# Mixer A's selective scan: one scan over both channel halves per state, and one product by C per state

## The edit

A state's two halves lie side by side in all buffers, and one scan runs over 1024 columns. The decay of the first column of each half is zero (DVE writes these zeros once, and ACT's exponentials leave column 0 out), so that a half doesn't see the one ahead of it. In the second stretch of a sequence the carried state is multiplied by the first column's decay (`set_carry`) and added to the first column of B * du (`add_carry`). POOL multiplies both halves by C in one instruction. The buffers change with this: two pairs of decay banks, one bank for B, three whole states of h, of hc and of B * du. `times_b` runs two states ahead, and the gate of the stretch before stands behind n = 1 instead of n = 0.

```diff
-    DEPTH = 4
-    KEPT = DEPTH // FT
-    WAITING = 6
-    FEED = 6
+    DEPTH = 3
+    KEPT = 3
+    WAITING = 3
+    FEED = 3
+    AHEAD = 2
...
-    decayed_in = sb("b_u", [P, FEED, CH])
+    decayed_in = sb("b_u", [P, FEED, FT, CH])
...
-    Y, B, O, A = 0, 2, 4, 5
-    NA = 3
+    Y, B, O, A = 0, 2, 3, 4
+    NA = 2
...
+    EARLY = NST - 3
...  (PE: broadcast and accumulate)
-                if i >= 2:
-                    pe.wait_ge(bu_ready, i - 1)
-                nc.tensor.matmul(ps[:, B + i % 2, :], sel[:, n, :], rows[:, cols(g)], start=True, stop=True)\
+                if i:
+                    pe.wait_ge(bu_ready, i)
+                nc.tensor.matmul(ps[:, B, :], sel[:, n, :], rows[:, cols(g)], start=True, stop=True)\
...
-                    pe.wait_ge(hc_ready, s + 1)
-                    nc.tensor.matmul(ps[:, Y + f, :], k.eye[:, :], hc[:, s % WAITING, :],
+                    pe.wait_ge(hc_ready, m + 1)
+                    nc.tensor.matmul(ps[:, Y + f, :], k.eye[:, :], hc[:, m % WAITING, f, :],
...  (ACT: the decays)
-                    if m >= NA:
-                        act.wait_ge(scanned, m - NA + 1)
-                    nc.scalar.activation(ps[:, A + m % NA, :], delta[:, f, cols(g)], ACT.Exp, scale=neg_a[:, f, n:n + 1])\
-                        .then_inc(decay_ready, 1)
+                    if f == 0 and m // FT >= NA:
+                        act.wait_ge(scanned, m // FT - NA + 1)
+                    nc.scalar.activation(ps[:, A + m % (NA * FT), 1:CH], delta[:, f, g * CH + 1:(g + 1) * CH], ACT.Exp,
+                                         scale=neg_a[:, f, n:n + 1]).then_inc(decay_ready, 1)
+                    if s == 0 and g % 2:
+                        for i in range(FT):
+                            nc.scalar.activation(first_decay[:, i, :], neg_a[:, i, :], ACT.Exp,
+                                                 scale=delta[:, i, g * CH:g * CH + 1]).then_inc(first_decayed, 1)
...  (DVE)
+            def set_carry(g, first, end):
...
+                dve.wait_ge(first_decayed, (g // 2 + 1) * FT)
+                nc.vector.tensor_tensor(carried_in[:, :, first:end], first_decay[:, :, first:end], state[:, :, first:end],
+                                        ALU.mult).then_inc(carry_set, 1)
+
+            def add_carry(m):
+                g, n = divmod(m, NST)
+                if g % 2 == 0:
+                    return
+                fed_to(m)
+                dve.wait_ge(carry_set, g // 2 * 2 + (1 if n < EARLY else 2))
+                nc.vector.tensor_tensor(decayed_in[:, m % FEED, :, 0:1], decayed_in[:, m % FEED, :, 0:1],
+                                        carried_in[:, :, n:n + 1], ALU.add).then_inc(carry_added, 1)
...
-                initial = state[:, s:s + 1] if half else 0.0
-                nc.vector.tensor_tensor_scan(h[:, s % DEPTH, :], ps[:, A + m % NA, :], decayed_in[:, m % FEED, :],
-                                             initial, ALU.mult, ALU.add).then_inc(scanned, 1)
+                a = A + m % NA * FT
+                nc.vector.tensor_tensor_scan(h[:, m % DEPTH, :, :].rearrange("p f c -> p (f c)"),
+                                             ps[:, a:a + FT, :].rearrange("p f c -> p (f c)"),
+                                             decayed_in[:, m % FEED, :, :].rearrange("p f c -> p (f c)"),
+                                             0.0, ALU.mult, ALU.add).then_inc(scanned, 1)
...
-                if g and n == 0:
+                if g and n == 1:
                     gate(g - 1)
...
+            nc.vector.memset(ps[:, A:A + NA * FT, 0:1], 0.0).then_inc(edges_zero, 1)
...
-            times_b(0)
+            for m in range(AHEAD):
+                times_b(m)
+            dve.wait_ge(edges_zero, 1)
             for m in range(NST * NCH):
-                scan(FT * m)
+                g, n = divmod(m, NST)
+                scan(m)
                 if m + 1 < NST * NCH:
-                    times_b(m + 1)
-                scan(FT * m + 1)
-                between(*divmod(m, NST))
+                    add_carry(m + 1)
+                if m + AHEAD < NST * NCH:
+                    times_b(m + AHEAD)
+                if g % 2 == 0 and n == NST - 2:
+                    set_carry(g + 1, 0, EARLY)
+                if g % 2 and n == 1:
+                    set_carry(g, EARLY, NST)
+                between(g, n)
...  (POOL)
-                for s in range(STEPS):
-                    n, f = divmod(s, FT)
-                    m = g * STEPS + s
-                    if f == 0 and m // FT + 2 in BY_POOL:
-                        feed(m // FT + 2)
+                for n in range(NST):
+                    m = g * NST + n
+                    if m + 2 in BY_POOL:
+                        feed(m + 2)
                     pool.wait_ge(scanned, m + 1)
...
-                    nc.gpsimd.tensor_tensor(hc[:, m % WAITING, :], h[:, s % DEPTH, :], c_sb[:, i % RING, :], ALU.mult)\
+                    nc.gpsimd.tensor_tensor(hc[:, m % WAITING, :, :], h[:, m % DEPTH, :, :],
+                                            c_sb[:, m % RING, :].unsqueeze(1).to_broadcast([P, FT, CH]), ALU.mult)\
                         .then_inc(hc_ready, 1)
                     if g + 1 < NCH:
-                        if s == 24:
+                        if n == 12:
                             pool.wait_ge(log_done, g + 2)
                             pool.wait_ge(o_read, use(g, DT1) + 1)
                             nc.gpsimd.tensor_tensor(both(delta, g + 1), both(delta, g + 1), both(du, g + 1), ALU.add)\
                                 .then_inc(delta_ready, 1)
-                        if s == 26:
+                        if n == 13:
                             pool.wait_ge(delta_ready, g + 2)
                             nc.gpsimd.tensor_tensor(both(du, g + 1), both(delta, g + 1), both(u, g + 1), ALU.mult)\
                                 .then_inc(du_ready, 1)
...
-                    if s % 6 == 1:
+                    if n % 3 == 0:
                         next(shared, None)
```

More of the change, by code:

```diff
@@ L305, in mixer_a_stage @@
     c_rows = nc.dram_tensor("c_rows", (2 * NST, T), F32, kind="Internal").ap()
-    decayed_in = sb("b_u", [P, FEED, CH])
+    decayed_in = sb("b_u", [P, FEED, FT, CH])
     b_sb = sb("b_sb", [P, 2, CH])
-    h = sb("h", [P, DEPTH, CH])
-    hc = sb("hc", [P, WAITING, CH])
+    h = sb("h", [P, DEPTH, FT, CH])
+    hc = sb("hc", [P, WAITING, FT, CH])
     c_sb = sb("c_sb", [P, RING, CH])
-    state = sb("state", [P, STEPS])
-    Y, B, O, A = 0, 2, 4, 5
-    NA = 3
+    state, carried_in, first_decay = [sb(n, [P, FT, NST]) for n in ("state", "carry", "first_decay")]
+    Y, B, O, A = 0, 2, 3, 4
+    NA = 2
     w_loaded, taps_loaded, pad_zero, folded, taps_ready, skip_ready, sel_set, a_ready, first_ready, first_read, o_ready, \
@@ L317, in mixer_a_stage @@
         z_ready, b_ready, rows_stored, decay_ready, bu_ready, scanned, hc_ready, y_added, yz_ready, \
-        x_folded, z_first, next_log, next_rstd, next_normed = [sem(n) for n in (
+        edges_zero, first_decayed, carry_set, carry_added, x_folded, z_first, next_log, next_rstd, next_normed = [sem(n) for n in (
             "w_loaded taps_loaded pad_zero folded taps_ready skip_ready sel_set a_ready first_ready first_read o_ready "
@@ L321, in mixer_a_stage @@
             "z_ready b_ready rows_stored decay_ready bu_ready scanned hc_ready y_added yz_ready "
-            "x_folded z_first next_log next_rstd next_normed").split()]
+            "edges_zero first_decayed carry_set carry_added x_folded z_first next_log next_rstd next_normed").split()]
     c_loaded = [sem(f"c_loaded{i}") for i in range(RING)]
@@ L337, in use, with kept @@
         return sum(len(v) for v in USES[:g]) + USES[g].index(what)
+    EARLY = NST - 3
+    def kept(m):
+        return m // (2 * NST) * NST + m % NST
     with stage, nc.Block() as block:
@@ L351, in save @@
             def save(m):
[L352 to L355, removed]
+                n = m % NST
+                sp.wait_ge(scanned, m + 1)
+                sp.dma_start(state[:, :, n:n + 1], h[:, m % DEPTH, :, CH - 1:CH],
+                             allow_slow_non_contiguous=True).then_inc(saved[kept(m) % KEPT], 16)
             for g in range(NCH):
@@ L363, in _ @@
                     if m >= RING:
-                        sp.wait_ge(hc_ready, (m - RING + 1) * FT)
+                        sp.wait_ge(hc_ready, m - RING + 1)
                     sp.dma_start(c_sb[:, m % RING, :], c_rows[NST + n:NST + n + 1, cols(g)].partition_broadcast(P))\
@@ L473, in accumulate @@
                 for f in range(FT):
-                    s = m * FT + f
                     if n == 0:
@@ L672, in times_b, with fed_to @@
                     dve.wait_ge(du_ready, g + 1)
[L673 to L677, removed]
-                    .then_inc(bu_ready, 1)
[L680 to L685, removed]
+                if m >= FEED:
+                    dve.wait_ge(scanned, m - FEED + 1)
```

(56 more changed lines are left out.)

## The program it belongs to

```python
def _selective_scan(u, delta, A, Bm, Cm, Dv):
    def step(h, inp):
        d_t, b_t, c_t, u_t = inp
        dA = jnp.exp(d_t[..., None] * A)
        dBu = d_t[..., None] * b_t[:, None, :] * u_t[..., None]
        h = dA * h + dBu
        y_t = jnp.einsum('bdn,bn->bd', h, c_t)
        return (h, y_t)
    h0 = jnp.zeros((u.shape[0], D_INNER, D_STATE), u.dtype)
    _, ys = lax.scan(step, h0, xs)
    return jnp.swapaxes(ys, 0, 1) + u * Dv
...
u = jax.nn.silu(xc)
dt, Bm, Cm = jnp.split(u @ x_proj_w.T, [DT_RANK, DT_RANK + D_STATE], axis=-1)
delta = jax.nn.softplus(dt @ dt_proj_w.T + dt_proj_b)
y = _selective_scan(u, delta, -jnp.exp(A_log), Bm, Cm, D) * jax.nn.silu(z)
out = y @ out_proj_w.T
```

## The kernel as it stood

| | us |
|---|---|
| median of 3 runs (1038.24 to 1041.28) | 1040.74 |
| the profiled execution's own time | 1040.51 |
| its span in the profile | 1038.4 |
| busy from 37 to 91 us (stretch g = 0): PE, DVE, ACT, POOL | 46.32, 53.00, 32.59, 45.63 of 54 |
| busy from 91 to 145 us (g = 1) | 51.82, 51.93, 30.53, 48.18 of 54 |
| busy from 145 to 199 us (g = 2) | 51.89, 51.74, 32.64, 46.96 of 54 |
| busy from 199 to 252 us (g = 3) | 46.12, 52.22, 29.40, 52.08 of 53 |

### One profiled run, no edit

The page is one execution under the profiler, slowest core; times in us unless marked ns, Lnnn a source line. Parts: engine busy times, 40 slices in busy tenths (PEclk is TensorE's granted clock), DMA queues, the critical chain, the costliest instruction groups (busy, mean ns, idle before and its releaser), DMA issues. The chain is left out here.

```text
span 1038.4 us, 16149 instructions
## 1 busy us (share of the span) xinstructions
PE 961.5 (93%) x4715; PEld 681.9 (66%) x4715; DVE 742.6 (72%) x1211; ACT 568.8 (55%) x1045; POOL 598.8 (58%) x467
## 2 busy tenths in 40 slices
PE   6888999898899999799999868988999999999998
PEld 2323333333566899799997426666656899999996
DVE  3899999999497566466666786776588666566665
ACT  6664655655433555355555677675733455555554
POOL 2589897999503864696523548530212855696522
PEclk9999999998999999899999989998999999999999
DMA  4223222352602142122103000000512022322104
GB/s 150 64 74 81 82 74 78 90 119 72 195 22 69 26 137 84 32 70 69 37 22 110 23 0 1 2 1 0 179 38 68 19 87 83 78 70 81 39 22 127
DMA packets 69103, 69.44 MB, mean 67 GB/s; under 512 B 14936, under 2 KB 51552, under 8 KB 69024
## 3 DMA queue, kind: packets, MB, share of 16 engines
q1 hardware_dynamic: 64032, 58.18, 19.4%
q0 software_dynamic: 4992, 10.23, 3.8%
HBM read 57.74 MB, written 10.62 MB: 66 GB/s over the span
## 5 line engine op out<-in xcount | busy, mean ns | idle before, releaser
L796 POOL TENSOR_TENSOR a_hc<-a_h,a_c_sb 128x512 f32<-128x512 f32 x128 | 159.5, 1270 | 26.6 <-DVE a_h L696 26.5
L481 PE MATMUL ps<-a_hc,eye 128*128 128x512 f32 x256 | 134.0, 638 | 10.8 <-POOL a_hc L796 10.1
L613 ACT ACTIVATE ps<-a_delta,a_neg_a 128x512 f32<-128x512 f32 x128 | 87.1, 689 | 76.1 <-DVE a_h L696 74.5
L481 PEld LDWEIGHTS ps<-a_hc,eye 128*128 128x128 f32 x256 | 45.2, 195 | 78.4 <-POOL a_hc L796 41.5
L1050 POOL DMA_INDIRECT g_rows<-xn_rows,g_source x39 | 37.1, 952 | 77.5 <-DVE g_source L1668 41.2
L1050 POOL DMA_INDIRECT f_rows<-xn_rows,f_source x39 | 37.2, 955 | 76.6 <-DVE f_source L1668 39.7
L696 DVE TENSOR_TENSOR_SCAN a_h<-ps,a_state,a_b_u 128x512 f32<-128x512 f32 x64 | 78.7, 1265 | 1.1 <-ACT ps L613 0.8
L1196 PE MATMUL ps<-f_ring_rounded,f_q_hi_rounded 128*128 x312 | 77.4, 338 | 0.0
L1196 PE MATMUL ps<-g_ring_rounded,g_q_hi_rounded 128*128 x312 | 77.1, 337 | 0.0
L696 DVE TENSOR_TENSOR_SCAN a_h<-ps,a_b_u 128x512 f32<-128x512 f32 x64 | 75.1, 1207 | 1.9 <-ACT ps L613 1.7
L676 DVE TENSOR_TENSOR a_b_u<-a_du,ps 128x1024 f32<-128x1024 f32 x57 | 68.1, 1195 | 0.7 <-PE ps L468 0.6
(11 more groups left out here) (471 smaller groups left out, 2762.9 us busy)
## 6 DMA issues: line engine op xcount, KB each, us to landing
a_c_sb<-c_rows SPq DMA_DIRECT2D x64, 256.0 KB, 3.4
f_ring<-in_gu SPq DMA_DIRECT2D x16, 469.0 KB, 4.4
g_ring<-in_gu SPq DMA_DIRECT2D x16, 469.0 KB, 4.6
f_ring<-in_dn SPq DMA_DIRECT2D x8, 512.0 KB, 6.3
g_ring<-in_dn SPq DMA_DIRECT2D x8, 512.0 KB, 6.5
xn_rows<-f_work SPq DMA_DIRECT2D x8, 256.0 KB, 4.2
f_rows<-token_rows SPq DMA_DIRECT2D x8, 256.0 KB, 4.8
xn_rows<-g_work SPq DMA_DIRECT2D x8, 256.0 KB, 4.0
```

The source lines that it names most:

```text
L481: nc.tensor.matmul(ps[:, Y + f, :], k.eye[:, :], hc[:, s % WAITING, :], start=False, stop=(n == NST - 1)).then_inc(y_added, 1)
L613: nc.scalar.activation(ps[:, A + m % NA, :], delta[:, f, cols(g)], ACT.Exp, scale=neg_a[:, f, n:n + 1])\
L796: nc.gpsimd.tensor_tensor(hc[:, m % WAITING, :], h[:, s % DEPTH, :], c_sb[:, i % RING, :], ALU.mult)\
```

## Forecast, written ahead of the run

DVE was taken to set the pace, busy for nearly the whole of mixer A. From 1040.7 us: DVE's net -2.5, waits -3, du stalls +12, tail +1, giving 1048 us, between 1040 and 1056.

## Measured

Change in run time: +3.3%.

The changed kernel takes 1074.47 us (median of 4 runs, 1069.77 to 1080.15), the kernel before 1039.49 beside it: a ratio of 1.0329 with a 95% interval of 1.03 to 1.0358, so about 34 us more. The profiled execution took 1073.96 us with a span of 1072.1. The forecast was 1048 us, at most 1056: the direction was right, the size far off.

What follows compares the result with a forecast made beforehand.

Steps and rivals of the forecast that it cites:

- Whether the stage gets slower: Whole kernel: slower by over 0.3% was given 0.74, within 0.3% 0.16, faster by over 0.3% 0.10.
- The size of that stall: At three ends of stretches in mixer A, DVE waits for du: 3.8 us, 4 to 5 where POOL also feeds B.
- DVE's own instructions: On DVE in mixer A, shorter scans against 32 added two-column additions: net 2.5 us less.
- POOL's du: At three ends of stretches, DVE wants du one state earlier and POOL gets there later: 12 us more in all.
- the tail: At the end, the last product starts only after the whole scan: 1 us more.
- 3 us of waits that the later gate and wider buffers would take away: DVE's waits in mixer A: the later gate and the wider decay buffers may take away 3 us.
- The additions: On DVE, 32 additions of two columns at 0.1 to 0.17 us each cost 4 us.
- The scans: On DVE, with 2.2 us per 1024-column scan, 32 plain pairs save 1.5 us and the 32 others 5.
- The way by which the time was to end level: Stalls half as long, POOL staying close behind DVE; savings cover them, ending at 1040 us; within 0.3% was given 0.16.

## Review

### Why the prediction had the direction right and the size wrong

The main cause of the 34 us: DVE, which paces mixer A, was made to wait, first for PE and then for POOL; taking the first away gave 16 us back, and the second after it another 17.

The first is the order of PE's work. PE broadcasts each row of B for DVE's product. The change takes that product two states ahead instead of one, while PE still adds the results of three states back in between. So a broadcast stands in PE's order behind additions that wait for POOL's product or, at the start of a stretch, for DVE's own gate (the product that closes the stretch before), which the change made later: 16.1 us of DVE waiting for B, where it was 0.6. With the additions put one state further back in PE's order, and nothing else, that wait fell to 3.4 us and the kernel to 1058.6 us from 1074.5.

Behind it stood DVE's tiny additions of the carried state (15.2 us), which wait for POOL's running instruction, and its wait for du (6.6 us), a product of POOL. With short additions and an earlier du as well, the kernel took 1041.1 us beside 1040.2 for the kernel before. That kernel leaves the carried state out, so it shows where the time went and is not one to use.

On DVE the terms close: 15.5 us more for B, 19.0 for the additions and the products that prepare them, 6.6 for du, less 7.9 for the scans, make 33.2 of the 34.8 us by which mixer A's last gate came later.

- Whether the stage gets slower: foreseen, with one of its three causes. du, the product of delta and u that the next stretch starts with, was said to come late because DVE wants it one state earlier; it did, by 3.81 us at the first end of a stretch, where 3.8 was worked out.
- The size of that stall: 12 us at three ends were foreseen, 6.6 at two came. At the other end DVE was itself late, by two additions that waited for POOL, the second of them for du's own instruction; when the additions were made short, the third stall appeared and the sum was 9.3 us.
- The failed step: no term for PE. The sum went over DVE's own instructions, POOL's du, the tail, and 3 us of waits that the later gate and wider buffers would take away. That the product's new place and the later gate would put PE's broadcast behind work not yet done was in the diff and not in the sum, and it cost DVE 15.5 us of waiting.
- The later gate was counted as a saving only. Its own waits did go, 2.4 us at the three ends. But PE then waited 6.3 us for it, and 7.3 of the 16.1 us of DVE's waits for B stand behind those three waits. The wider decay buffers saved nothing: the scans waited 3.4 us for decays instead of 2.5.
- The additions, the second step that failed: 0.1 to 0.17 us each, 4 us in all, was the estimate, from the fixed part of longer products. Most were 0.13 us, but eight took 1.2 to 1.8 us, for 15.2 in all, and the four products that prepare them, which the sum left out, took 3.8 more. The products they were sized by read one operand from PSUM; the additions read both from SBUF. The Trainium skill, "SBUF — State Buffer", section "Who interferes with whom", says that a VectorE instruction with two SBUF inputs contends with a GpSimd one that reads SBUF and that the later of the two is blocked; the trace agrees, as the long additions end within 0.03 us of POOL's instruction, and with the operand in PSUM all 32 had a mean of 0.13.
- The scans: 6.5 us saved was foreseen from start to start, and the step held: one long scan takes 2.20 us from start to start, where 2.2 was assumed. Their busy time, which counts whole records, fell by 7.9 (145.9 against 153.8).
- The tail: 1 us was foreseen, 1.8 came. From the end of the last scan to the end of the last gate it is 5.19 us, 3.35 before.
- The way by which the time was to end level was that the du stalls come out half as long. They did, 6.6 us of 12, but because one of the three was hidden behind the additions, and waits of another kind came on top.

The parts don't simply add. Shortening the additions alone saved 11 us of DVE's time and nothing of the kernel's (1077.4 us): DVE waited 4.5 us longer for B and du, and 5.0 at a wait for decays that this edit itself put in. Once PE's order was mended, additions and du together were worth 17. Making the product only one state ahead took the waits for B and du away as hoped, but DVE then waited 16 us in sum for ACT's decays and its additions took 35.8 us; the kernel took 1107.7 us, 1081.1 with short additions.

Three things stay open. What the single bank of B costs in the changed kernel was not separated: a second one was not tried, as the eight banks are full. In the kernel before, one bank alone cost 18 us; but with PE's order mended the changed kernel has a single bank too, and DVE waits only 3.4 us for B. The later gate was not run by itself. And the lower clock has a share that no run separates. At five of the nine waits for B, matmuls ahead of the broadcast ran at the lower level; from the durations of the same kinds at the upper level in this trace, an estimate is that some 8 of the 16.1 us would not have arisen there. But in the run with PE's order mended the granted clock over mixer A was 0.94 as in the change, and all but 3.4 us of the waits were gone: the clock made the broadcasts later, PE's order passed that on to DVE.

### What to carry to other kernels

When a change wants a hand-over earlier from a producer that works in fixed order, or gives it fewer buffers, follow that producer's order and ask what the hand-over now stands behind, work of the consumer itself included. The producer's busy share does not show this: PE was busy for 209 of mixer A's 229 us before and for 219 of 263 after. A saving on the pacing engine may be worth little until the next wait behind it is looked at: read what each wait ends on after taking the first away. A two-column instruction is not small if it has to wait for another engine's instruction: size it by rows with operands in the same memories.

### What was not expected of the hardware

A DVE addition of 128x2 elements took 0.13 us with POOL idle and up to 1.77 us when POOL was inside an instruction. Placed behind a product, where POOL was at work at most of its starts, its mean was 1.12 us. With one operand in PSUM all 32 took 0.12 to 0.16 us, though POOL stayed busy for over 0.3 us more at 16 of them; in the change nine started so, and all nine lasted until POOL was done.
